# Attention and mixture-of-experts block on one core: the image stretch unrolled with the first two images placed for themselves, the weight split later, six result buffers, table values read early

**Trace summary.** How to read it: one execution, slowest core, us unless ns; L and a number is a source line. 1 busy time by engine, 2 the same in 40 slices (tenths; PEclk the granted TensorE clock), 3 DMA queues, 4 the chain that set the end, 5 groups by cost and what they waited for, 6 DMA issues and landing times.

```text
span 967.7 us, 17571 instructions
## 1 busy us (share of the span) xinstructions
PE 739.2 (76%) x4193; PEld 668.7 (69%) x4193; DVE 661.6 (68%) x2132; ACT 537.9 (56%) x1195; POOL 554.4 (57%) x552
## 2 busy tenths in 40 slices
PE   3568778767767650079999999999999999993443
PEld 2456666556545530079999999999999999993332
DVE  2378788978778654057777777777777677773544
ACT  2455455546555422057777777777777677871000
POOL 1006677777777777516666757667766666664000
PEclk9797797979887865589999999999999999997555
DMA  5226244343342323112334243243526222423997
GB/s 181 65 80 199 94 138 146 127 144 126 110 161 75 122 82 135 62 43 83 114 85 155 85 148 87 79 156 86 161 83 193 75 85 80 143 90 132 346 330 262
DMA packets 53320, 124.61 MB, mean 129 GB/s; under 512 B 13081, under 2 KB 29250, under 8 KB 51234
## 3 DMA queue, kind: packets, MB, share of 16 engines
q1 hardware_dynamic: 29858, 77.09, 26.0%
q0 software_dynamic: 17088, 35.55, 10.7%
q10 hardware_dynamic: 6336, 11.54, 3.3%
HBM read 65.35 MB, written 58.79 MB: 128 GB/s over the span
## 4 chain that ended last, share of the span: by engine, by line
PE 50%; POOL 18%; DMA 10%; issue 8%; DVE 8%; ACT 4%; SPq 1%; POOLq 1%; DVEq 0%; ACTq 0%
POOL rows L1131 17%; PE pR L395 7%; DMA z<-outs 7%; PE pM L400 6%; PE pM L401 6%; PE pM L402 6%; PE pT L400 3%; PE pT L402 3%; PE pT L401 3%; PE pX L402 3%; PE pX L400 3%; PE pX L401 3%; DMA xg<-rows 2%; DVE stats L771 1%; PE pM L422 1%
## 5 line engine op out<-in xcount | busy, mean ns | idle before, releaser
L1151 POOL DMA_INDIRECT outs<-y_tm,orow x276 | 304.0, 1101 | 174.9 <-DVE y_tm L1064 112.8
L1131 POOL DMA_INDIRECT rows<-f_tm,slot x256 | 246.6, 963 | 154.6 <-DVE slot L956 78.2
L1036 DVE TENSOR_TENSOR hl<-t_cm,hh 128x768 fp32r<-128x768 f32 x184 | 176.8, 961 | 51.3 <-ACT hh L716 48.1
L400 PE MATMUL pM<-hh,weights 128*128 128x384 f32 x368 | 128.4, 349 | 0.0
L401 PE MATMUL pM<-hl,weights 128*128 128x384 f32 x368 | 124.4, 338 | 0.0
L402 PE MATMUL pM<-hh,weights 128*128 128x384 f32 x368 | 124.1, 337 | 0.0
L706 ACT ACTIVATE t_cm<-pT,cols 128x384 f32<-128x384 f32 x184 | 97.2, 578 | 46.5 <-PE pT L402 41.5
L706 ACT ACTIVATE t_cm<-pX,cols 128x384 f32<-128x384 f32 x184 | 97.0, 573 | 0.0
L716 ACT ACTIVATE hh<-t_cm 128x768 fp32r<-128x768 f32 x92 | 77.9, 847 | 31.1 <-PE pM L402 25.7
L1024 DVE TENSOR_TENSOR xl<-pR,xh 128x384 fp32r<-128x384 f32 x92 | 51.3, 557 | 53.9 <-ACT xh L697 53.3
L395 PE MATMUL pR<-ident,xg 128*128 128x128 f32 x276 | 47.8, 283 | 43.3 <-DMA xg<-rows 39.9
(11 more groups left out here) (185 smaller groups left out, 1605.3 us busy)
## 6 DMA issues: line engine op xcount, KB each, us to landing
xg<-rows SPq DMA_DIRECT2D x92, 198.0 KB
images<-in_x SPq DMA_DIRECT2D x32, 512.0 KB, 4.2
z<-outs SPq DMA_DIRECT2D x16, 1024.0 KB, 7.9
x2d<-images SPq DMA_DIRECT2D x16, 512.0 KB
images<-x2d SPq DMA_DIRECT2D x16, 512.0 KB
out<-images ACTq DMA_DIRECT2D x16, 512.0 KB, 7.8
rows<-z SPq DMA_DIRECT2D x16, 396.0 KB, 3.2
outs<-y_tm,orow POOLq DMA_INDIRECT x276
```

Source lines behind the costliest of these rows:

```text
L400: pe.matmul(dst, ah, bh, start=start, stop=False)
L1036: ve.tensor_tensor(hl[half][:, :], h[half][:, 0:HALF * TILE], hh[half][:, :].bitcast(F32), ALU.subtract)\
L1131: po.indirect_dma_start(rows[:, :], bass.IndirectOffsetOnAxis(ap=slot[par][:, k, s:s + 1], axis=0), f_tm[par][:, s, :], None).then_inc(row ...
L1151: po.indirect_dma_start(outs[:, :], bass.IndirectOffsetOnAxis(ap=orow[j][:, s:s + 1], axis=0), y_tm[j][:, s, :], None).then_inc(outs_sent[ ...
```

**Starting point.**

| stretch, us | busy us: PE | DVE | ACT | POOL | PEclk | DMA share | GB/s |
|---|---|---|---|---|---|---|---|
| 0 to 50 | 23.08 | 15.80 | 17.48 | 2.95 | 0.86 | 0.40 | 125 |
| 50 to 100 | 36.61 | 41.25 | 26.95 | 16.98 | 0.81 | 0.42 | 133 |
| 100 to 150 | 38.12 | 40.41 | 28.99 | 35.98 | 0.85 | 0.34 | 113 |
| 250 to 300 | 36.91 | 40.19 | 24.67 | 38.11 | 0.81 | 0.32 | 106 |
| 350 to 400 | 8.62 | 15.80 | 6.74 | 37.94 | 0.53 | 0.27 | 96 |
| 500 to 850 | 346.99 | 267.07 | 269.51 | 231.58 | 1.00 | 0.38 | 116 |
| 888 to 892 | 0.00 | 0.57 | 0.00 | 0.00 | 0.50 | 0.95 | 391 |
| 900 to 935 | 15.58 | 16.94 | 0.00 | 0.00 | 0.55 | 0.94 | 332 |
| 950 to 955 | 1.97 | 3.38 | 0.00 | 0.00 | 0.50 | 0.85 | 287 |
| 960 to 968 | 1.97 | 3.41 | 0.00 | 0.00 | 0.50 | 0.35 | 143 |

**Reference program.**

```python
x = x + conv_ref(_ln_c(x), gamma, beta, W_qkv, temperature, W_out, b_out, 8)
# conv_ref: t = LN(x as tokens) * gamma + beta; q, k, v = t @ W_qkv (heads of 32 channels)
#   q = l2norm(q) * exp(temperature); k = l2norm(k)      (norms over the 1024 tokens)
#   out = softmax(q k^T * 8) v  (32 x 32 per head);  out @ W_out + b_out
t = _to_tokens(x)
t = t + ffn_ref(_ln_t(t), Wg, bg, W1, b1, W2, b2)
# ffn_ref: top_w, top_i = top_k(xf @ Wg + bg, 2); top_w = softmax(top_w)
#   for e in range(8):
#     h = gelu(xf @ W1[e] + b1[e]);  out += w_dense[:, e] * (h @ W2[e] + b2[e])
x = _from_tokens(t, x)
```

**Change tried.**

1. `phase1` has no loop any more: the pieces of all 16 images are sorted by place and unrolled. Images 0 and 1 have places of their own (`PLACE_0`, `PLACE_1`), the others share `PLACE_2`, shifted by 20.5 for each image.
2. The weight splits move: `weight_hi(e)` was at 16.4 + 12.3 e, and is now at 57.3 + 20.5 e; `weight_lo(e)` was at 18.45 + 12.3 e, and is now 5.8 behind `weight_hi(e)`.
3. The constants are turned in `pX2` in place of `pM`, the first two Gram products no longer wait for them (the product behind does), and the part of the VectorE constants that waits for ScalarE is a piece of its own ahead of image 0's `ss`. `zero_rows` on GpSimd goes ahead of the sends of image 13.
4. Every engine reads the table of loop bounds (`last_turns`) ahead of its first expert work, where the read stood after that work.
5. The last stretch has six buffers for the loaded results (four of them in the space of weights that are no longer used by then) where it had two, with a semaphore each, and its loops are unrolled too.

```diff
-PERIOD = 41.0
-PLACE = dict(
-    x_turn=0.0, ln1=13.1, rstd1=15.7, nb1=17.9, xhat=19.3, ...
+HALF_PERIOD = 20.5
+PLACE_0 = dict(
+    x_turn=15.16, ln1=-10.09, rstd1=0.86, nb1=-1.84, xhat=10.00, t_turn=21.44, tcm=19.40, gram=19.80, gram_out=10.19,
+    gw=21.85, gwk=19.75, wgw=12.41, scores=30.94, ss=25.46, sct=28.38, rnorm=31.07, qk=28.46, scm=31.36,
+    softmax_in=40.17, exps=32.73, softmax_out=44.70, n=40.58, n_out=50.18, m=48.76, m_out=55.87, y=54.82, x2=52.94,
+    x2_turn=58.28, ln2=63.55, rstd2=63.88, nb2=64.79, lg=66.77, xf_a=75.15, xf_b=66.66, top=69.34, gate_exp=72.59,
+    ranks=72.32, rows=74.80, ...
+PLACE_1 = dict(
+    x_turn=23.25, ln1=21.99, rstd1=23.91, nb1=27.26, xhat=31.20, t_turn=37.58, ...
+    ranks=86.73, rows=92.33, ...
+PLACE_2 = dict(
+    x_turn=41.49, ln1=52.01, rstd1=56.39, nb1=55.91, xhat=60.01, t_turn=60.44, ...
+    gate_exp=115.05, ranks=105.77, rows=112.46, ...
+WEIGHTS_AT, WEIGHTS_LO = 57.3, 5.8
...
+        z_all = z + [images[:, n:n + 2, :].rearrange("p n (s k c) -> p (n s) k c", k=TOP, c=C) for n in range(IMAGES, BUFFERS + E * W_IMAGES, 2)]
...
+        z_loaded = [sem(f"z_loaded{i}") for i in range(len(z_all))]
...
+        def place(name, n):
+            return (PLACE_0, PLACE_1, PLACE_2)[min(n, 2)][name] + max(n - 2, 0) * HALF_PERIOD
+
         def phase1(engine, pieces, extra=()):
...
-            for r in range(stages + 1):
-                turn(r)
-            with engine.Fori(stages + 1, pairs) as r:
-                turn(r)
-            for r in range(pairs, pairs + stages):
-                turn(r)
+            order = [(place(name, n), fn, n) for n in range(IMAGES) for name, fn in pieces]
+            order += [(at, fn, 0) for at, fn in extra]
+            for _, fn, n in sorted(order, key=lambda piece: piece[0]):
+                fn(n, n % 2)
+
+        def last_turns(engine):
             engine.wait_ge(S["table_ready"], 2)
-            lasts = [engine.value_load(...) for e in range(E)]
+            return [engine.value_load(...) for e in range(E)]
...
             for n in range(IMAGES):
-                sp.wait_ge(S["z_added"], n + 1)
-                load_z(n, n % 2)
+                if n >= len(z_all):
+                    sp.wait_ge(S["z_added"], n - len(z_all) + 3)
+                load_z(n)
...
-                if early(n):
-                    pe.wait_ge(S["consts_out"], 4)
-                else:
+                if not early(n):
                     pe.wait_ge(S["m_ready"], n - 1)
...
             def gw_mm(n, par):
                 pe.wait_ge(S["gram_ready"], n + 1)
+                if early(n):
+                    pe.wait_ge(S["consts_out"], 4)
...
-            phase1(act, chain, extra=[(PLACE["xhat"] + 0.01, constants)] + [(PERIOD * (0.4 + e * 0.3), weight_hi(e)) for e in range(E)]
-                   + [(PERIOD * (0.5 + e * 0.3), load_more_weights(e + 2)) for e in range(E - 2)])
+            phase1(act, chain, extra=[(place("xhat", 0) + 0.01, constants)] + [(weights_at(e), weight_hi(e)) for e in range(E)]
+                   + [(weights_at(e) + WEIGHTS_LO + 2.0, load_more_weights(e + 2)) for e in range(E - 2)])
...
-            phase1(po, chain, extra=[(PERIOD * 2.9, zero_rows)])
-            phase2(po, turn)
+            phase1(po, chain, extra=[(place("send_0", IMAGES - 3) - 0.01, zero_rows)])
+            phase2(po, last_turns(po), turn)
```

More of the change, by code:

```diff
@@ L58 @@
 ACT_HI = (True, False, True, False)
-PERIOD = 41.0
-PLACE = dict(
[L63 to L67, removed]
+HALF_PERIOD = 20.5
[4 more added lines that the diff above has]
+    x2_turn=58.28, ln2=63.55, rstd2=63.88, nb2=64.79, lg=66.77, xf_a=75.15, xf_b=66.66, top=69.34, gate_exp=72.59,
+    ranks=72.32, rows=74.80, send_0=21.65, send_1=21.85, send_2=22.05, send_3=22.25)
+PLACE_1 = dict(
+    x_turn=23.25, ln1=21.99, rstd1=23.91, nb1=27.26, xhat=31.20, t_turn=37.58, tcm=45.59, gram=35.00, gram_out=34.44,
+    gw=38.28, gwk=45.82, wgw=45.56, scores=57.89, ss=58.64, sct=63.84, rnorm=58.29, qk=63.23, scm=59.26,
+    softmax_in=64.10, exps=64.87, softmax_out=69.05, n=68.70, n_out=70.28, m=72.13, m_out=74.94, y=73.92, x2=75.86,
+    x2_turn=78.23, ln2=80.06, rstd2=81.60, nb2=85.58, lg=87.72, xf_a=93.54, xf_b=90.70, top=89.78, gate_exp=92.07,
+    ranks=86.73, rows=92.33, send_0=66.09, send_1=66.29, send_2=66.49, send_3=66.69)
+PLACE_2 = dict(
+    x_turn=41.49, ln1=52.01, rstd1=56.39, nb1=55.91, xhat=60.01, t_turn=60.44, tcm=66.37, gram=60.13, gram_out=65.47,
+    gw=60.63, gwk=70.19, wgw=69.39, scores=72.24, ss=76.23, sct=80.09, rnorm=77.12, qk=77.16, scm=78.84,
+    softmax_in=83.49, exps=85.26, softmax_out=88.10, n=81.45, n_out=88.97, m=82.94, m_out=96.51, y=89.34, x2=93.28,
+    x2_turn=93.12, ln2=98.54, rstd2=101.48, nb2=104.19, lg=105.05, xf_a=114.99, xf_b=107.08, top=110.23,
+    gate_exp=115.05, ranks=105.77, rows=112.46, send_0=68.04, send_1=68.24, send_2=68.44, send_3=68.64)
+WEIGHTS_AT, WEIGHTS_LO = 57.3, 5.8
 BUFFERS = 8
@@ L204, in build @@
         sem2 = lambda name: [sem(f"{name}{i}") for i in range(2)]
-        x_loaded, xr_loaded, x2_stored, w_staged, xg_loaded, outs_sent, z_loaded = map(
-            sem2, ("x_loaded", "xr_loaded", "x2_stored", "w_staged", "xg_loaded", "outs_sent", "z_loaded"))
+        x_loaded, xr_loaded, x2_stored, w_staged, xg_loaded, outs_sent = map(
+            sem2, ("x_loaded", "xr_loaded", "x2_stored", "w_staged", "xg_loaded", "outs_sent"))
+        z_loaded = [sem(f"z_loaded{i}") for i in range(len(z_all))]
         x2_back, result_stored = sem("x2_back"), sem2("result_stored")
@@ L223, in early, with phase2 @@
             return isinstance(n, int) and n < 2
+        def place(name, n):
+            return (PLACE_0, PLACE_1, PLACE_2)[min(n, 2)][name] + max(n - 2, 0) * HALF_PERIOD
         def phase1(engine, pieces, extra=()):
[L228 to L239, removed]
-            for r in range(stages + 1):
-                turn(r)
-            with engine.Fori(stages + 1, pairs) as r:
-                turn(r)
-            for r in range(pairs, pairs + stages):
-                turn(r)
-        def phase2(engine, turn):
+            order = [(place(name, n), fn, n) for n in range(IMAGES) for name, fn in pieces]
[3 more added lines that the diff above has]
+        def last_turns(engine):
             engine.wait_ge(S["table_ready"], 2)
-            lasts = [engine.value_load(table[0:1, e:e + 1], min_val=LEAST * (e + 1) - 1, max_val=E * (MOST + 1))
-                     for e in range(E)]
+            return [engine.value_load(table[0:1, e:e + 1], min_val=LEAST * (e + 1) - 1, max_val=E * (MOST + 1))
+                    for e in range(E)]
+        def phase2(engine, lasts, turn):
             g0 = 0
@@ L268, in phase3 @@
         def phase3(engine, *pieces):
-            with engine.Fori(0, IMAGES // 2) as r:
+            for n in range(IMAGES):
                 for piece in pieces:
-                    for par in range(2):
-                        piece(r * 2 + par, par)
+                    piece(n, n % 2)
         @block.sync
@@ L359, in _ @@
             sp.wait_ge(S["fill_ready"], 2)
-            sp.wait_ge(S["table_ready"], 2)
+            lasts = last_turns(sp)
             for e in range(2):
@@ L370, in _, with load_z @@
                 sp.wait_ge(x2_stored[par], 16 * IMAGES // 2)
-            all_pairs = phase2(sp, turn)
+            all_pairs = phase2(sp, lasts, turn)
             outs_v = outs[0:TOP * ALL, :].rearrange("(n p s k) c -> n p (s k c)", s=SUBS, p=P, k=TOP)
-            def load_z(n, par):
-                sp.dma_start(z[par][:, :, :, :].rearrange("p s k c -> p (s k c)"), outs_v[n]).then_inc(z_loaded[par], 16)
+            def load_z(n):
+                b = n % len(z_all)
+                sp.dma_start(z_all[b][:, :, :, :].rearrange("p s k c -> p (s k c)"), outs_v[n]).then_inc(z_loaded[b], 16)
             for e in range(E):
@@ L552, in turn_constants @@
                 pe.wait_ge(S["vecs_loaded"], 16 * 3)
-                pe.transpose(pM[1][:, 0:P], vecs, ident[:, :])
+                pe.transpose(pX2[:, BANK:BANK + P], vecs, ident[:, :])
                 pe.wait_ge(S["fold_steps"], FOLD_STEPS)
@@ L556, in turn_constants @@
                     v0 = 2 * INNER + g * P
-                    pe.matmul(pM[1][:, sub_of(1 + g)], wqkv[:, v0:v0 + P], fold[:, :], start=True, stop=True)
-                pe.matmul(pM[1][:, 3 * P:3 * P + E], centre[:, :], wg[:, :], start=True, stop=True)
-                pe.matmul(pM[0][:, :], fold[:, :], wqkv[:, 0:2 * INNER], start=True, stop=True).then_inc(S["consts_turned"], 1)
+                    pe.matmul(pX2[:, BANK + (1 + g) * P:BANK + (2 + g) * P], wqkv[:, v0:v0 + P], fold[:, :], start=True, stop=True)
+                pe.matmul(pX2[:, BANK + 3 * P:BANK + 3 * P + E], centre[:, :], wg[:, :], start=True, stop=True)
+                pe.matmul(pX2[:, 0:BANK], fold[:, :], wqkv[:, 0:2 * INNER], start=True, stop=True).then_inc(S["consts_turned"], 1)
             pe.wait_ge(S["pool_consts"], POOL_CONSTS)
```

(30 more changed lines are left out.)

**Predicted.** The prediction took GpSimd's sends to bound the image stretch and DMA at some 340 GB/s the last stretch. It summed 966.7 - 11 (first send) - 4 (table read) - 3 (last stretch) = 948.7, say 949 us, range 939 to 958.

**After the run.** Faster: a run takes 2.9% less time than it did.

The changed kernel takes 939.09 us (median of 4 runs, 938.21 to 939.76); the kernel before took 967.86 us beside it. The ratio is 0.9712, with a 95% interval of 0.9673 to 0.9752. The profiled execution took 939.76 us, with a span of 938.0 us.

A forecast was written before the change was run, and what follows sets the result against it.

The forecast's parts named there:

- The direction: Whole kernel: faster by over 1% given 0.90, within 1% 0.07, slower 0.03.
- the bound of the image stretch: Image stretch: GpSimd's 256 sends and 251 gaps, about 323 us, bind it; unrolling shortens neither send nor gap.
- three terms of the sum: Gains taken off 966.7 us: 11 us ahead of the first send, 4 at the experts' start, 3 in the last stretch.
- the size of the head's gain: Ahead of GpSimd's first send: of 14.8 us load wait and weight splits, 11 us would be gained.
- Table read: Start of the experts: VectorE's 5.0 us register read leaves the path, less what TensorE's order keeps; 4 us gained.
- Last stretch: End of kernel: about 25 MB at some 340 GB/s need 74 of 81 us; six buffers fill holes, 3 us gained.
- The rival named in the prediction: Image stretch: row numbers every 21.5 us or more against GpSimd's 20.2 give about 972 us; slower had chance 0.03.

**Why the prediction was right in sum, and where its steps missed.**

The measured time, 939.1 us, is 10 us under the forecast of 949 and lies just inside the range, 939 to 958. The direction and the bound of the image stretch were right; three terms of the sum were mis-sized, and one gain was not foreseen. The profiled spans differ by 29.7 us: 18.9 up to GpSimd's first send of rows, 0.5 between its first send and its last, 9.6 from there to the first load of the last stretch, 0.7 behind. That the time is still inside the range is luck: the first part gave more than forecast and the last less. With the images of the last stretch taken in pairs again, and nothing else altered, the kernel took 925.0 us, below the range.

**The main cause of the outcome: the weight split left the way of the first images.** GpSimd sends 256 row blocks one after the other in 327.8 us before and 327.3 after, so the image stretch moves by as much as its first send does, and that came at 58.5 us in place of 77.4. With everything else as changed, the old places and the weight split back at its old times, the kernel took 960.1 us with a first send at 76.6; with the weight split late and the places still old it took 940.0 us with a first send at 57.4. That one part of the change is 20.1 us of the 29. The unrolling, which is in both of these kernels, gave the image stretch almost nothing: 76.6 us against 77.4 in the kernel before, with the changed constants in it too.

**Step that failed: the size of the head's gain, 11 us forecast, 18.9 measured.** The prediction counted 14.8 us of load wait and weight splits on the chain ahead of the first send, took 2.3 us off for a pair of splits that stays, and took a further part off, because the constants and the next images' pieces would fill the hole. They did not. The chain with the weights early holds 6.93 us of load wait, four pairs of high parts (about 1.07 us each) and four of low parts (about 1.29 us each), and the chain with them late holds one low pair (1.19 us): 6.9 + 4.3 + 5.2 - 1.2 = 15.2 us. The first send moved by 19.2 us. Of the other 4 us, 2.4 stand in the Gram products: with the weights early the chain goes through those of three images ahead of the first send (9.24 us), with the weights late through those of two (6.82 us). So a split placed ahead of a piece of image 1 or 2 also delays image 0, whose later pieces stand behind it on an in-order engine, and the delay was passed on. The rest was not tied to rows. Moving the first expert's split alone behind image 0's normalisation (956.6 us against 960.1; first send 6.0 us earlier) shows that the wait for the staged load was about a third of it in the first send, and less in the time.

**The new places of the first two images were worth almost nothing here.** The prediction did not separate them from the weights. With weights late they change 940.0 us into 939.1, which is not clear of noise; only with weights early do they matter (960.1 to 948.4 us), since they too let ScalarE normalise image 0 ahead of the wait for the load. Two edits that remove the same wait are not worth the sum of both.

**Table read: 4 us forecast, about 3 measured.** Rightly placed: VectorE's 5.00 us idle for register reads is gone. With the read put back behind the first expert work the kernel took 942.2 us, so the read is worth 3.1 us. The two traces of before and after differ by 5.6 us there; about 2 us of that go with a spell of TensorE at a granted clock of 0.60 in the kernel before, after 2.3 us in which it had stood still, and this share was not tested by itself. The Trainium skill, in "TensorE: Matmul & The Clock Gate", section "Part 1: The HAM clock gate", says that the array's clock comes through a gate that is set by how busy the engine has been of late. The traces agree as to the direction: the clock was 0.50 after the long idle time ahead of the experts, and it fell again behind those 2.3 us without work.

**Last stretch: 3 us forecast, 0.7 measured in the profiles, and for another reason than the one given.** The prediction held the DMA to be the limit at some 340 GB/s. With six buffers it moved 420 GB/s, so the stretch could have been far shorter. But the change also reordered the pieces: two additions then two results before, one addition and its result at a time after. Each image then waits for its own addition (1.24 us), its eight transposes at half clock (1.96 us) and its result (about 1.2 us), 4.48 us times 16 = 72 us of the 80. With the old pair order and the six buffers the kernel took 925.0 us in place of 939.1, and the last stretch 64.2 us in place of 79.9. The large change in buffers moved the time little because its gain turned into a new wait.

**Not foreseen: about 3 us in the middle of the expert stretch.** The profiled execution of the kernel before lost 2.5 us at one pair of tiles (12.44 us from one pair's marks to the next at 751 to 764 us, where 9.9 is the rule). TensorE had waited 2.2 us for a load of rows just ahead of it, up to 750.4 us, and the first matmuls behind took 0.52 us each in place of 0.34. The longest wait of TensorE's weight loads for such a load between 500 and 860 us was 2.4 us in that profile, and 1.3 to 2.3 us in the others. The change does not touch this part, and one kernel with the change in it (old places, only the first expert's split moved) lost as much at one pair, 12.52 us for the 9.9. From the second pair's marks to the last pair's 438.3 us passed before, 435.0 after, and 435.3 to 437.9 in the six others. So most of it looks like variation from one execution to the next and not like a gain of the change; whether a part is the change's is open. The kernel before also spread the widest (962.5 to 969.3 us).

The rival named in the prediction, row numbers coming too slowly for GpSimd, did not occur: it waited 55.4 us in all for row numbers with the first send at 58.5 us, and VectorE was 41.3 of 50 us busy from 50 to 100 us, with the weights in that stretch too.

**What to carry to other kernels.**

When one in-order engine is saturated from its first item to its last, its stage ends as early as the first item arrives: take everything off the path of the first item (here work for a much later stage, and a wait for its load), and try that before the places of the items are tuned. When a loop over pairs is unrolled, or buffers are added, keep the interleaving of independent items: look in the chain after for one item's steps in a row on two engines with no DMA between them. And measure parts of a change in all combinations where they remove the same wait.

**What the runs showed of the hardware that was not expected.**

- With loads of 1 MB queued six deep the DMA moved 416 to 427 GB/s between DRAM and the core's memory, in loads and stores mixed too, where the same traffic moved 332 and 344 over stretches of 35 us with two buffers and each load issued behind an addition. The Trainium skill, in "DMA: Bandwidth & Descriptors", section "Where 436 GB/s comes from", gives 435 GB/s as the ceiling of the ports and about 358 GB/s as the limit of the DRAM side, and says that the second binds between DRAM and the core's memory, beside a measurement of 425 GB/s for 16 MB. In this case, with one core at work, the measurement decides: 427 GB/s is above 358 and near the ceiling of the ports.
- A send of rows by an indirect DMA costs GpSimd 0.96 us, and 0.30 us of issue behind it, in a loop or unrolled: 1.26 us in each kernel here.
